# Half the denominators' matrix products, two additions on GpSimd, routing totals on TensorE

## The chip, the cores and the metric

The kernel runs on one core of a Trainium2 chip. The metric is the device time of one execution in microseconds: 3529.23 us, the median of three runs (3523.86 to 3530.86).

## The reference

The input x has 16 sequences of 512 rows of 256 numbers. It is normalised row by row (without a scale), and two layers start from that xn, each with a normalisation LN of its own that has scale and bias, and each with xn as its residual:

```
out = x + (xn + attention(xn)) + (xn + experts(xn))
attention: h = LN(xn); c_q = h @ w_down_q.T; c_kv = h @ w_down_kv.T           (256 -> 128)
           q, k, v = c @ w_up.T, 16 heads of 64; rotary turn of q and k
           softmax(q k^T / 8) v, all heads side by side @ w_out.T              (1024 -> 256)
experts:   scores = LN(xn) @ centroids.T for 8192 rows and 8 experts
           expert e takes the 1024 best rows that are not taken yet (e = 0..7)
           each expert: gelu(LN(row) @ w1 + b1) @ w2 + b2, written back to the row's place
```

The choice of rows is exact, so the scores and the 1024th best value of each expert are found without rounding.

## The kernel before

The program has three stages, one after the other: the layer norms and expert scores, the attention with the routing beside it, and the experts' feed-forward. Only the attention stage is changed (function attention_stage, from L253).

It handles the 16 sequences in turn; a hardware loop holds an even and an odd sequence and runs seven times, and the last two sequences are written out behind it. A sequence begins with V for all heads (values, L458) and then goes through eight pairs of heads (PAIRS), p = 0 to 7. Pair p does the scores of its own heads for four key tiles, and prepares later pairs: the row maxima of pair p+1 and the projections of pair p+2. At p = 4 the next sequence's rows are transposed, at p = 5 its latents are computed, and after the last pair 64 float32 products (out_pair, L540) project the output.

What passes between the engines in a pair:

- scores (L498) writes one key tile of both heads into one of two PSUM tiles of the ring; ScalarE takes the exponential from there into probs (exps, L670). There is no subtraction: the row maxima are part of the product.
- times_v (L513) multiplies a key tile of probs with V into at_out; denominators (L524) multiplies all four key tiles of probs with a matrix of ones into at_mixed. Float32 products count as two instructions each, so the denominators are 2 x 4 x 2 = 16 instructions per pair, on 64 of the 128 columns of the array, as are those of times_v.
- maxima (L478) writes the products of pair p+1 into one PSUM tile, at_maxima, four times; after each, VectorE reduces it (reduce, L857). maxima_rows (L494) transposes the result and VectorE writes it into qD (row_maxima, L870).
- project (L466) computes qA, qB, kA and kB of pair p+2 into the single tile at_mixed; VectorE multiplies each with cosine or sine (rotate, L861), and GpSimd adds the two halves (sum_q L981, sum_k L988).
- rounded and rounded_k (L650, L664) round q and k on ScalarE in eight casts, VectorE computes what the rounding left out (k_rest L846, q_rest L853), GpSimd does it for one head of q (q_rest, L976).
- VectorE transposes the denominators out of at_mixed (den_rows, L877), takes reciprocals and spreads them again (reciprocals, L883), and scales at_out (normalise, L889).

The tile at_mixed is shared: its uses are numbered in the order of x_order (L357), and each use waits until the one ahead has been read (semaphores x_full and x_read).

All engines carry out the order written in the functions body (L549 TensorE, L677 ScalarE, L896 VectorE, L1010 GpSimd). TensorE works one pair behind with V: in pair p it does key tiles 0 and 1 of pair p-1, scores 0 and 1, the denominators of pair p-1, maxima 0, qA, key tile 2, maxima 1, qB, scores 2, maxima 2, kA, key tile 3, maxima 3, scores 3, kB and the rows. Behind the eight pairs it projects six of them, finishes pair 7, and projects the last two.

Beside this the routing runs on VectorE, one step per pair (route_first at a pair's start, route_second at its end). Each expert needs 13 totals over the 128 partitions (SUMS); VectorE counts into cnt, and GpSimd sums over the partitions with a partition_all_reduce into tot (sum_partitions, L995). There are 13 for each of seven experts, 91 in all; the last two sequences have none.

Of the kernel before, what the change touches and what calls it, by code (L numbers as in the profile page):

```python
# [9 lines left out]
I32 = mybir.dt.int32  # L10
# [3 lines left out]
RADD = bass.bass_isa.ReduceOp.add  # L14

P = 128
S = 512
# [235 lines left out]
def attention_stage(nc, t, a, B):  # L253
# [18 lines left out]
    with ExitStack() as c:  # L272
# [3 lines left out]
        def sem(name):  # L276
# [37 lines left out]
        posi = sb("rt_posi", [P, NT], I32)  # L314
# [15 lines left out]
        rec_step = sem("rec_step")  # L330
        h32_ready, hhi_ready, hlo_ready = sem("h32_ready"), sem("hhi_ready"), sem("hlo_ready")
        c32_ready, chi_ready, clo_ready = sem("c32_ready"), sem("chi_ready"), sem("clo_ready")
        z_loaded, res_loaded, res_stored, reload = sem("z_loaded"), sem("res_loaded"), sem("res_stored"), sem("reload")
        rt_step, rt_asked, rt_count, rt_total, rt_list, rt_rows, rt_scattered = [
            sem("rt_" + n) for n in ("step", "asked", "count", "total", "list", "rows", "scattered")]
# [21 lines left out]
        def x_order(kind):  # L357

            order = []
            for p in range(PAIRS):  # L360
                order += [("den", p - 1)] if p else []
                order += [(w, p + 2) for w in ("qA", "qB", "kA", "kB")] if p + 2 < PAIRS or kind != "odd_last" else []
                order += [("list", j) for j in range(2) if LIST_AT.get((kind, j)) == p]
            return order + [("den", PAIRS - 1)]

        LIST_AT = {("odd", 0): 4, ("odd", 1): 5, ("even_last", 1): 0}
# [13 lines left out]
        ROUNDS = len(SHIFTS)  # L382
        SUMS = ROUNDS + 2
# [42 lines left out]
        def _(pe):  # L426
# [97 lines left out]
            def denominators(b, xs, p):  # L524
                pe.wait_ge(x_read, x_at(xs, ("den", p)))
                pe.wait_ge(ring_read, ring_at(b, "S", p, TQ - 1) + 1)
                for kt in range(TQ):
                    for head in range(2):
                        last = T.matmul(xb[head * DH:(head + 1) * DH], t["ones"][:, 0:DH], probs[:, p % 2, kt, head],  # L529
                                        start=(kt == 0), stop=(kt == TQ - 1))  # L530
                last.then_inc(x_full, 1)

# [16 lines left out]
            def body(i, odd, last_two):  # L549
# [3 lines left out]
                for p in range(PAIRS):  # L553
                    g = PAIRS * b + p
                    prev = (b, g - 1, p - 1)
# [11 lines left out]
                    if p:  # L567
                        times_v(*prev, 0)
                        times_v(*prev, 1)
                    scores(b, g, p, 0)  # L570
                    scores(b, g, p, 1)
                    if p:
                        denominators(b, xs, p - 1)
                    mxs(0)
                    proj("qA")
                    if p:
                        times_v(*prev, 2)
                    mxs(1)
                    proj("qB")
# [886 lines left out]
```

## Time and profile before

| what | value |
|---|---|
| median of the runs | 3529.23 us |
| the profiled execution, its own time | 3519.53 us |
| its span | 3517.5 us |
| TensorE busy | 3150.4 us, 90% |
| VectorE busy | 2330.2 us, 66% |
| ScalarE busy | 1471.8 us, 42% |
| GpSimd busy | 977.2 us, 28% |
| mean granted TensorE clock | 0.968 |
| the costliest group on TensorE | products with V, 520.6 us |
| the denominators' products | 466.9 us, 2048 instructions |

Busy time is what an engine's instructions cover; matrix products overlap each other's ends, so TensorE's busy time has its short waits partly covered. The page also names the chain that ended last; it begins only in the feed-forward stage, so it says nothing of the attention.

### The profile page before, as it was taken

Reading aid. Unit: us, or ns where it says so; the run is one execution under the profiler, and the core shown is the slowest. Engines: PE = TensorE matmul, PEld = TensorE weight load, DVE = VectorE, ACT = ScalarE, POOL = GpSimd, SP = SyncE. Lnnn points to the kernel's source line nnn. Section 1 sums busy time; section 2 is a strip of 40 time slices with the busy share of each in tenths; the row PEclk is TensorE's granted clock in tenths of the full one; section 3 lists DMA queues with packets and bytes.
Section 4 is the critical chain, followed back from the end, with each engine's and each line's share of the span. In section 5 each row is a group of like instructions: output and inputs, shape, how many; then the busy total and the mean of one; then the engine's idle time right before and its main releaser. Section 6 shows DMA issues by size and latency. Waiting matters only on the chain. (4 is left out here: it accounts for less than half of the span.)

```text
span 3517.5 us, 42077 instructions
## 1 busy us (share of the span) xinstructions
PE 3150.4 (90%) x13308; PEld 1782.4 (51%) x13308; DVE 2330.2 (66%) x3435; ACT 1471.8 (42%) x1959; POOL 977.2 (28%) x780
## 2 busy tenths in 40 slices
PE   4589998999999989999999899999999999698888
PEld 1244544454545444545454545454545454387777
DVE  4468585858575858585858576858585747366655
ACT  3444453535344535453535353535344444132222
POOL 2222221212131212221312131312221434354543
PEclk8689999999999999999999999999999999899999
DMA  6300000000000000000000000000000000323231
GB/s 221 131 1 7 13 7 13 7 13 7 13 7 13 7 13 7 13 7 13 7 13 7 13 7 13 7 13 7 13 7 12 7 13 1 93 81 104 79 105 37
DMA packets 77835, 100.94 MB, mean 29 GB/s; under 512 B 16688, under 2 KB 60592, under 8 KB 77360
## 3 DMA queue, kind: packets, MB, share of 16 engines
q1 hardware_dynamic: 67248, 72.97, 6.3%
q0 software_dynamic: 10368, 25.21, 2.2%
q8 instruction: 117, 1.92, 0.2%
q14 instruction: 102, 0.84, 0.1%
HBM read 64.57 MB, written 33.59 MB: 28 GB/s over the span
## 5 line engine op out<-in xcount | busy, mean ns | idle before, releaser
L675 ACT ACTIVATE at_probs<-at_ring 128x1024 f32<-128x1024 f32 x512 | 523.8, 1023 | 725.8 <-PE at_ring L509 722.7
L859 DVE TENSOR_REDUCE at_mx<-at_maxima 128x2 f32<-128x1024 f32 x512 | 621.0, 1213 | 47.0 <-PE at_maxima L491 34.2
L519 PE MATMUL at_out<-at_probs,at_V 128*64 128x512 f32 x2048 | 520.6, 610 | 11.3 <-DVE at_oT L894 11.3
L491 PE MATMUL at_maxima<-at_kA,at_qC 128*128 128x512 f32 x1024 | 379.6, 452 | 103.9 <-DVE at_kA L850 61.2
L529 PE MATMUL at_mixed<-at_probs,ones 128*64 128x512 f32 x2048 | 466.9, 598 | 0.0
L850 DVE TENSOR_TENSOR at_kA<-at_kr,at_kA 64x512 fp32r<-64x512 f32 x256 | 206.5, 806 | 335.4 <-ACT at_kA L662 325.2
L508 PE MATMUL at_ring<-at_qC,at_kA 128*128 128x512 f32 x1024 | 421.9, 412 | 1.4 <-ACT at_V L685 0.3
L986 POOL TENSOR_TENSOR at_qr<-at_rot 128x512 f32<-128x512 f32 x128 | 162.6, 1271 | 922.0 <-issue 604.4
L509 PE MATMUL at_ring<-at_qD,at_kB 72*128 72x512 f32 x1024 | 407.9, 398 | 0.0
L491 PEld LDWEIGHTS at_maxima<-at_kA,at_qC 128*128 128x128 f32 x1024 | 157.2, 191 | 453.6 <-DVE at_mx L859 226.5
L979 POOL TENSOR_TENSOR at_qD<-at_qr,at_qC 64x512 fp32r<-64x512 f32 x128 | 210.3, 1643 | 511.8 <-ACT at_kA L662 511.6
L881 DVE STREAM_TRANSPOSE at_den_t<-at_mixed 128x512 f32<-128x512 f32 x128 | 91.8, 717 | 386.1 <-PE at_mixed L529 384.0
L658 ACT CAST at_qC<-at_qr 64x512 fp32r<-64x512 f32 x256 | 158.0, 617 | 341.1 <-POOL at_qr L986 334.9
L529 PEld LDWEIGHTS at_mixed<-at_probs,ones 128*64 128x64 f32 x2048 | 137.1, 136 | 269.1 <-issue 269.1
L508 PEld LDWEIGHTS at_ring<-at_qC,at_kA 128*128 128x128 f32 x1024 | 194.8, 190 | 146.0 <-DVE at_qD L873 64.2
L544 PE MATMUL at_maxima<-at_wo,at_oT 128*128 128x256 f32 x1024 | 240.1, 394 | 30.2 <-DVE at_qD L873 30.2
L1240 PE MATMUL ff_ps_o<-ff_w,ff_hh 128*128 128x256 f32 x1536 | 210.5, 288 | 43.4 <-DVE ff_hh L1318 43.4
L685 ACT COPY at_V<-at_ring 128x1024 f32<-128x1024 f32 x64 | 64.9, 1015 | 430.6 <-PE at_ring L433 430.6
L544 PEld LDWEIGHTS at_maxima<-at_wo,at_oT 128*128 128x128 f32 x1024 | 196.6, 196 | 79.3 <-DVE at_qD L873 35.4
L1240 PEld LDWEIGHTS ff_ps_o<-ff_w,ff_hh 128*128 128x128 f32 x1536 | 201.9, 192 | 59.3 <-DVE ff_hh L1318 51.4
L519 PEld LDWEIGHTS at_out<-at_probs,at_V 128*64 128x64 f32 x2048 | 115.7, 135 | 222.1 <-issue 178.3
L509 PEld LDWEIGHTS at_ring<-at_qD,at_kB 72*128 72x128 f32 x1024 | 195.4, 191 | 39.4
(162 smaller groups left out, 4829.1 us busy)
## 6 DMA issues: line engine op xcount, KB each, us to landing
rows_scratch<-ln_zb SPq DMA_DIRECT2D x16, 1024.0 KB, 8.5
at_zr<-rows_scratch SPq DMA_DIRECT2D x32, 512.0 KB, 3.4
ff_raw<-in_w SPq DMA_DIRECT2D x16, 1024.0 KB, 8.2
ln_x<-in_x SPq DMA_DIRECT2D x16, 512.0 KB, 3.9
rows_scratch<-at_zr SPq DMA_DIRECT2D x16, 512.0 KB, 3.0
raw_wq<-in_wq SPq DMA_DIRECT2D x1, 1024.0 KB
raw_wk<-in_wk SPq DMA_DIRECT2D x1, 1024.0 KB
at_wo<-in_woT SPq DMA_DIRECT2D x1, 1024.0 KB
```

Source lines behind the costliest of these rows:

```text
L491: last = T.matmul(mb[:, i], qC[:, par, head, q * P:(q + 1) * P], kA[:, par, head], start=True, stop=True)
L508: T.matmul(slot[:, head], kA[:, par, head, keys], qC[:, par, head], start=True, stop=False)
L509: last = T.matmul(slot[:, head], kB[0:DH + MROWS, par, head, keys], qD[0:DH + MROWS, par, head], start=False, stop=True)
L519: last = T.matmul(po[head * DH:(head + 1) * DH], V[:, kt, h * DH:(h + 1) * DH], probs[:, p % 2, kt, head], start=(kt == 0), stop=(kt == TQ ...
L529: last = T.matmul(xb[head * DH:(head + 1) * DH], t["ones"][:, 0:DH], probs[:, p % 2, kt, head], start=(kt == 0), stop=(kt == TQ - 1))
L544: last = T.matmul(mb[:, q // 2, (q % 2) * D:(q % 2 + 1) * D], oT[:, p, q * P:(q + 1) * P], wo[:, p], start=(p == 0 and q % 2 == 0), stop=( ...
L675: A.activation(probs[:, p % 2, kt], ring[ring_local(b, "S", p, kt) % 2][:], ACT.Exp, scale=SCALE).then_inc(ring_read, 1)
L850: V_.tensor_tensor(kA[o, par, head], kr[s], kA[s, par, head].bitcast(F32), ALU.subtract).then_inc(alo_ready, 1)
L859: V_.tensor_reduce(mx[:, 2 * j:2 * j + 2], mb[:], AX.X, ALU.max, negate=True).then_inc(m_read, 1)
L979: G.tensor_tensor(qD[0:DH, p % 2, 0], qr[0:DH], qC[0:DH, p % 2, 0].bitcast(F32), ALU.subtract).then_inc(qlo_ready, 1)
L986: G.tensor_tensor(qr[:], rot[:, 0], rot[:, 1], ALU.add).then_inc(qr_ready, 1)
L1240: last = T.matmul(acc(q), xx, ww, start=(f == 0 and m == 0 and q % 2 == 0), stop=(f == NF - 1 and m == 2), skip_group_check=True)
```

## The change

The denominators use the sum of two key tiles: GpSimd adds key tiles 0 and 1 of probs into halves[0] and 2 and 3 into halves[1] (each 128x1024, both heads), and TensorE multiplies these two with ones instead of the four tiles. TensorE no longer works a pair behind: all scores of pair p are followed, at the pair's end, by its own key tiles 0 to 2, the denominators and key tile 3. The routing's totals are a product of ones with cnt on TensorE, through at_mixed, between kA and kB, which VectorE copies into tot. ScalarE does all eight casts ahead of the pair's first exponential; VectorE does both k rests and the q rest at the start of its pair, and normalises ahead of qB. To make room den_t shares its memory with rec, and posi with ge. All output pairs are projected together behind pair 7.

```diff
-        den_t = sb("den_t", [P, S])
+        halves = sb("halves", [P, 2, 2, S])
+        den_t = rec
@@ x_order
             for p in range(PAIRS):
-                order += [("den", p - 1)] if p else []
-                order += [(w, p + 2) for w in ("qA", "qB", "kA", "kB")] if ...
+                order += [(w, p + 2) for w in ("qA", "qB", "kA")] if ahead else []
+                order += [("total", p)] if kind in TOTALS and TOTALS[kind] + p < SUMS else []
+                order += [("kB", p + 2)] if ahead else []
                 order += [("list", j) ...]
+                order += [("den", p)]
+        TOTALS = {"even": 0, "odd": PAIRS}
@@ TensorE
-            def denominators(b, xs, p):
+            def denominators(b, xs, g, p):
                 pe.wait_ge(x_read, x_at(xs, ("den", p)))
-                pe.wait_ge(ring_read, ring_at(b, "S", p, TQ - 1) + 1)
-                for kt in range(TQ):
+                for half in range(2):
+                    pe.wait_ge(halves_added, 2 * g + half + 1)
                     for head in range(2):
-                        last = T.matmul(xb[...], t["ones"][:, 0:DH], probs[:, p % 2, kt, head], ...)
+                        last = T.matmul(xb[...], t["ones"][:, 0:DH], halves[:, half, head], ...)
+            def total(xs, e, p):
+                k = TOTALS[xs[1]] + p
+                width = CANDS if 1 <= k <= ROUNDS else 1
+                pe.wait_ge(x_read, x_at(xs, ("total", p)))
+                pe.wait_ge(rt_count, SUMS * e + k + 1)
+                T.matmul(xb[:, 0:width], t["ones"][:], cnt[:, 0:width], start=True, stop=True).then_inc(x_full, 1)
@@ TensorE body, the new order of a pair
+   scores 0, scores 1, mxs(0), proj("qA"), mxs(1), scores 2, proj("qB"), mxs(2), scores 3, proj("kA"),
+   total, mxs(3), proj("kB"), maxima_rows, [transpose_z | latents], [earlier],
+   times_v 0, 1, 2, denominators, times_v 3
-                for p in range(PAIRS - 2):
-                    out_pair(b, p)
-                (times_v, denominators of the last pair)
-                for p in (PAIRS - 2, PAIRS - 1):
+                for p in range(PAIRS):
                     out_pair(b, p)
@@ ScalarE body
                         rounded(g + 1, p + 1, 0, done)
+                        rounded(g + 1, p + 1, 1, None)
+                        rounded_k(p + 1)
                     exps(b, g, p, 0)
-                        rounded(g + 1, p + 1, 1, None)
                     exps(b, g, p, 1)
-                        rounded_k(p + 1)
@@ VectorE body, the new order of a pair
+   route_first, k_rest 0, k_rest 1, q_rest, den_rows, red(0), turn("qA"), reciprocals, red(1), normalise,
+   turn("qB"), red(2), turn("kA"), take_total, red(3), turn("kB"), row_maxima, route_second
+            def take_total(xs, p):
+                n = x_at(xs, ("total", p))
+                dve.wait_ge(x_full, n + 1)
+                V_.tensor_copy(tot[:], xb[:, 0:CANDS]).then_inc(x_read, 1)
@@ GpSimd body: q_rest, add_half 0, sum_q, add_half 1, sum_k
-            def sum_partitions(e, j):
-                G.partition_all_reduce(tot[:, 0:width], cnt[:, 0:width], P, RADD).then_inc(rt_total, 1)
+            def add_half(b, xs, g, p, half):
+                pool.wait_ge(ring_read, ring_at(b, "S", p, 2 * half + 1) + 1)
+                if half == 0 and not (isinstance(g, int) and g == 0):
+                    pool.wait_ge(x_full, (x_at(xs, ("den", p - 1)) if p else xs[0] - 1) + 1)
+                G.tensor_tensor(halves[:, half], probs[:, p % 2, 2 * half], probs[:, p % 2, 2 * half + 1],
+                                ALU.add).then_inc(halves_added, 1)
```

## Rows read from the trace of the kernel before

**Rows 1.** Busy time of each engine (count), granted clock, DMA: the attention stage.
```profile
110.00:3020.00 2910.00, 2685.75 (x10631) 1395.88 (x10630) 1995.20 (x2931) 1297.25 (x1705) 722.07 (x576) 0.98 0.03 11
```
**Rows 2.** The residual addition of each sequence, and the last two sequences' stretches.
```profile
L942 DVE TENSOR_TENSOR at_zr<-at_zr,at_maxima x16: 1220/1221/1223, 372.4 to 3034.8; 128x1024 f32<-128x1024 f32 x16
2697.53:2874.73 177.20, 167.67 (x665) 87.50 (x664) 108.68 (x138) 80.41 (x105) 64.73 (x55) 0.98 0.04 10
2874.73:3034.76 160.03, 151.37 (x607) 76.53 (x605) 90.49 (x113) 71.22 (x92) 58.51 (x54) 1.00 0.03 7
```
**Rows 3.** VectorE in order of time (start, duration, idle before): a steady pair.
```profile
2937.73 0.72 DVE L881 STREAM_TRANSPOSE at_den_t<-at_mixed 128x512 f32<-128x512 f32 x1 [4.37 <-PE at_mixed L529]
...
2941.25 0.71 DVE L887 STREAM_TRANSPOSE at_rec<-at_rec_col 128x512 f32<-128x512 f32 x1
2941.88 1.19 DVE L859 TENSOR_REDUCE at_mx<-at_maxima 128x2 f32<-128x1024 f32 x1
2942.99 0.68 DVE L867 TENSOR_TENSOR at_rot<-at_mixed,at_sin 128x512 f32<-128x512 f32 x1
...
2955.89 0.72 DVE L881 STREAM_TRANSPOSE at_den_t<-at_mixed 128x512 f32<-128x512 f32 x1 [4.37 <-PE at_mixed L529]
```
**Rows 4.** TensorE in order of time: a sequence's end and the next one's head.
```profile
1063.93 0.40 PE L508 MATMUL at_ring<-at_qC,at_kA 128*128 128x512 f32 x1
...
1064.86 0.39 PE L431 MATMUL at_mixed<-at_cl,at_wk 128*128 128x512 f32 x1
...
1067.85 10.63 PE L544 MATMUL at_maxima<-at_wo,at_oT 128*128 128x256 f32 x48 [2.02 <-DVE at_qD L873]
1078.40 2.80 PE L519 MATMUL at_out<-at_probs,at_V 128*64 128x512 f32 x12
1081.03 3.60 PE L529 MATMUL at_mixed<-at_probs,ones 128*64 128x512 f32 x16
1084.46 1.03 PE L519 MATMUL at_out<-at_probs,at_V 128*64 128x512 f32 x4
...
1088.94 0.58 PE L431 MATMUL at_ring<-at_wv,at_cl 128*128 128x512 f32 x1
...
1094.88 0.47 PE L508 MATMUL at_ring<-at_qC,at_kA 128*128 128x512 f32 x1
...
1098.62 0.73 PE L491 MATMUL at_maxima<-at_kA,at_qC 128*128 128x512 f32 x2 [1.43 <-DVE at_kA L850]
...
1108.06 0.27 PE L496 MATMUL at_maxima<-ident,at_mx 128*8 128x128 f32 x1
```
**Rows 5.** Groups by line: busy us, mean ns, idle before.
```profile
L675 ACT ACTIVATE at_probs<-at_ring 128x1024 f32<-128x1024 f32 x512 | 523.8, 1023 | 725.8 <-PE at_ring L509 722.7
L662 ACT CAST at_kA<-at_kr 64x512 fp32r<-64x512 f32 x256 | 157.9, 617 | 18.4 <-POOL at_kr L993 15.7
L1170 POOL TENSOR_TENSOR ff_rows<-ff_rows,ff_b 128x1024 f32<-128x1024 f32 x16 | 38.4, 2403 | 0.4
L538 PE MATMUL at_mixed<-at_rt_work,ones 128*128 128x64 f32 x30 | 5.8, 275 | 0.0
```
**Rows 6.** GpSimd in order of time: the sum behind an all-reduce.
```profile
1051.36 1.26 POOL L986 TENSOR_TENSOR at_qr<-at_rot 128x512 f32<-128x512 f32 x1 [7.78 <-issue]
```
**Rows 7.** VectorE and GpSimd at once, in order of time.
```profile
1205.79 1.22 DVE L873 TENSOR_TENSOR at_qD<-at_maxima,at_own 8x1024 fp32r<-8x1024 f32 x1
1205.84 1.29 POOL L993 TENSOR_TENSOR at_kr<-at_rot 128x512 f32<-128x512 f32 x1 [3.10 <-DVE at_rot L867]
...
1210.24 2.39 POOL L974 TENSOR_TENSOR at_cl<-at_h,at_cl 128x1024 fp32r<-128x1024 f32 x1 [3.11 <-ACT at_cl L648]
1210.37 2.35 DVE L807 TENSOR_TENSOR at_rt_avail<-at_rt_avail,at_rt_work 128x64 f32<-128x64 f32 x1
```
**Rows 8.** Windows, columns as in the first group: a sequence's head, another shortly behind.
```profile
1098.60:1108.30 9.70, 7.69 (x31) 5.08 (x31) 8.21 (x10) 6.05 (x9) 1.59 (x2) 1.00 0.00 1
1640.00:1660.00 20.00, 18.29 (x66) 9.40 (x65) 16.98 (x26) 10.17 (x14) 4.64 (x4) 0.90 0.00 1
```

More of the change, by code:

```diff
@@ L333, in attention_stage @@
         z_loaded, res_loaded, res_stored, reload = sem("z_loaded"), sem("res_loaded"), sem("res_stored"), sem("reload")
-        rt_step, rt_asked, rt_count, rt_total, rt_list, rt_rows, rt_scattered = [
-            sem("rt_" + n) for n in ("step", "asked", "count", "total", "list", "rows", "scattered")]
+        rt_step, rt_count, rt_list, rt_rows, rt_scattered = [
+            sem("rt_" + n) for n in ("step", "count", "list", "rows", "scattered")]
         start = sem("start")
@@ L522, in times_v @@
                     last.then_inc(pv_full, 1)
-            def denominators(b, xs, p):
+            def denominators(b, xs, g, p):
                 pe.wait_ge(x_read, x_at(xs, ("den", p)))
-                pe.wait_ge(ring_read, ring_at(b, "S", p, TQ - 1) + 1)
-                for kt in range(TQ):
+                for half in range(2):
+                    pe.wait_ge(halves_added, 2 * g + half + 1)
                     for head in range(2):
-                        last = T.matmul(xb[head * DH:(head + 1) * DH], t["ones"][:, 0:DH], probs[:, p % 2, kt, head],
-                                        start=(kt == 0), stop=(kt == TQ - 1))
+                        last = T.matmul(xb[head * DH:(head + 1) * DH], t["ones"][:, 0:DH], halves[:, half, head],
+                                        start=(half == 0), stop=(half == 1))
                 last.then_inc(x_full, 1)
+            def total(xs, e, p):
[4 more added lines that the diff above has]
+                T.matmul(xb[:, 0:width], t["ones"][:], cnt[:, 0:width], start=True, stop=True).then_inc(x_full, 1)
             def earlier(xs, e, j):
@@ L596, in body @@
                             earlier(xs, i, j)
+                    for kt in range(TQ - 1):
+                        times_v(b, g, p, kt)
+                    denominators(b, xs, g, p)
+                    times_v(b, g, p, TQ - 1)
                 g = PAIRS * b + PAIRS - 1
                 pe.wait_ge(m_rows, g + 1 if last else g + 2)
-                for p in range(PAIRS - 2):
-                    out_pair(b, p)
-                for kt in range(TQ - 1):
-                    times_v(b, g, PAIRS - 1, kt)
-                denominators(b, xs, PAIRS - 1)
-                times_v(b, g, PAIRS - 1, TQ - 1)
-                for p in (PAIRS - 2, PAIRS - 1):
+                for p in range(PAIRS):
                     out_pair(b, p)
@@ L914, in body @@
                         k_rest(g + 1, p + 1, 0)
+                        k_rest(g + 1, p + 1, 1)
+                        q_rest(g + 1, p + 1)
                     if p:
@@ L923, in body @@
                     red(1)
+                    if p:
+                        normalise(b, last, g - 1, p - 1)
                     turn("qB")
-                    if nxt:
-                        q_rest(g + 1, p + 1)
                     red(2)
                     turn("kA")
+                    if ("total", p) in X[xs[1]]:
+                        take_total(xs, p)
                     red(3)
-                    if p:
-                        normalise(b, last, g - 1, p - 1)
                     turn("kB")
@@ L1018, in body @@
                         q_rest(g + 1, p + 1)
-                    if not last_two and PAIRS * odd + p < SUMS:
-                        sum_partitions(i, PAIRS * odd + p)
+                    add_half(b, xs, g, p, 0)
                     if ahead:
                         sum_q(x_at(xs, ("qB", p + 2)), g + 2)
+                    add_half(b, xs, g, p, 1)
                     if ahead:
```

52 lines of the change are left out of this document (20 added, 32 removed).

## The prediction

> **What bounds the kernel now.** I read the busy time by stage first, then the groups of instructions, then TensorE's and VectorE's instructions in order of time. The attention stage takes 2910 of 3517.5 us, TensorE busy 92% of it, VectorE 69%, ScalarE 45%, GpSimd 25% [rows 1]. A sequence takes 178.9 us: the residual add that ends each runs 16 times, from 372.4 to 3034.8; the last two intervals are 177.2 and 160.0, and (3034.8 - 372.4 - 337.2)/13 = 178.9 [rows 2].
>
> TensorE is busy, yet much of a pair goes at VectorE's pace. The maxima have one PSUM tile and the projections another, so both ping-pong between the engines. A steady pair runs from one transpose of the denominators to the next, 2937.73 to 2955.89, 18.16 us; from the first reduction to the last rotation VectorE has no gap, then it idles 4.37 us until TensorE has made the 16 half-width products of the denominators [rows 3]. So a pair is a lockstep of some 10.6 us, which VectorE sets, and then a block that TensorE sets.
>
> TensorE's slots, start to start [rows 4]: one key tile of scores 0.93 (four products), so one projection (three) 0.70; one maxima 0.57, its 0.73 of busy time less the 0.17 by which a product's end lies behind its slot (0.40 against 0.23); three key tiles times V 2.63, a fourth by itself 0.96 (1.03 less what it shares with the next), the denominators 3.43, six output pairs 10.55, the values 5.94. For a hand-over between engines I add 0.06.
>
> **The change, part by part.** Half the denominators' products go: 3.43/2 = 1.72 us per pair, 128 x 1.72 = 220 us if TensorE alone counted. But the products with V, and the denominators, now stand in one block behind the lockstep instead of partly inside it (before, key tiles 2 and 3 ran between maxima, 1.9 us, where TensorE would otherwise have waited for VectorE). So a timetable of a changed pair is needed. Time 0 is its first score product.
>
> TensorE: scores 0 and 1 to 1.98 (0.1 for the change of tile shape), maxima 0 at 1.98, its end 2.71, projection qA to 3.25. VectorE: reduction 0 at 2.76 to 3.98, rotation qA to 4.70, reciprocal and transpose to 5.61, reduction 1 at 5.53 to 6.72, normalise to 7.35, rotation qB to 7.95, reduction 2 to 9.10 (a reduction 1.19, or 1.22 from standstill; 0.63 start to start behind the transpose; a rotation 0.68, which I take for the normalise too, as both are passes over 128x512 [rows 3]). TensorE beside it: maxima 1 waits for reduction 0 and runs 4.03 to 4.60, scores 2 to 5.54, qB to 6.24, maxima 2 waits to 6.78, scores 3 to 8.29, kA to 8.99, its end 9.17; rotation kA 9.20 to 9.90.
>
> Now the routing's total. It stands between kA and maxima 3 and shares the PSUM tile, so it waits for rotation kA: 9.95. It is two instructions (a float32 product counts as two: 30 for 15 calls) of at most 0.275 us [rows 5]; I take 0.3 us of slot and 0.45 to the end. Maxima 3 then starts at 10.25 and ends 10.98, reduction 3 runs 11.03 to 12.25, the transpose of the maxima's rows comes at 12.30. Without a total, maxima 3 starts at 9.15, kB at 9.95, reduction 3 at 9.93 to 11.15, the rows at 11.20. A total thus costs 1.1 us of TensorE's time; GpSimd's reduction that it replaces was not on this path. Its bounds: 0 (if the hand-overs fit into another wait) and 1.5.
>
> Then the block: rows 0.3, key tiles 0 to 2 2.63, denominators 1.72, key tile 3 0.96, change of shape 0.15 twice: 12.30 + 5.8 = 18.1 us with a total, 17.0 without.
>
> What must be hidden in it. (a) GpSimd's sums. A 128x1024 addition takes 2.40 us there [rows 5], one form of the same size; I take that, with 2.3 as lower bound and 4.9 (twice) as upper. The exponentials take 1.02 [rows 5]: exponential 1 ends at 3.2, sum 0 runs to 5.65; exponential 3 starts at 8.5, sum 1 runs 9.6 to 12.0. The denominators ask at 15.3 (14.2 without a total): 2 to 3 us of slack, so zero, and even at 4.9 us only 0.3 in a pair without total. Queued behind sum 0 is qr's sum (can start at 8.0), behind sum 1 kr's (rotation kB ends 12.85): nothing late. (b) kr at 14.1 feeds six of ScalarE's eight casts (the first two need qr alone), 0.62 each [rows 5]: kA of head 0 at 14.8, of head 1 at 16.7, kB done 17.9. Exponential 0 of the next pair can start at 19.2 at the earliest, so moving three casts ahead of it costs nothing. (c) VectorE: row maxima to 14.1, routing 2.1, both k rests and the q rest to 18.2, then the denominators' transpose to 18.9. Reduction 0 of the next pair waits for TensorE until 18.1 + 2.76 = 20.9: 2.0 us of slack; with a port collision of 1.1 (below) 0.9 left. (d) the all-reduce leaves GpSimd. The sum behind it started 7.78 us late with no wait that the profile shows [rows 6]; that is its true price, and it delays kr, ScalarE's casts and the k rests, though only part of this reached TensorE; I count no gain for it beyond the timetable.
>
> Sequence heads. There ScalarE begins its casts only when V is copied. Before, maxima 0 waited 1.43 us for the k rest, at 1098.62, 3.7 us behind the first scores at 1094.88, and the rows came at 1108.06 [rows 4]. Now both k rests and the q rest stand before reduction 0: it starts at about 101.2 on that clock instead of 99.4, and exponential 0 is behind all eight casts, at 101.0. Carried through the same steps the head pair takes 21.2 us with a total, 20.1 without; before, 13.2 to the rows, 0.2, and its V and denominator block of 7.0: 20.4. A loss of 0.8 per sequence. At the other end the 2.02 us stall ahead of the output pairs [rows 4] goes, since VectorE's row maxima are now covered by the block.
>
> **The sum.** A sequence: values 5.9, head 21.2, seven pairs, z transposes and latents with their gaps 4.4, outputs 64 x 0.22 = 14.1 and 0.4. Even sequences, seven pairs with a total: 126.7, in all 172.8 (rounded up 0.1). Odd ones, four with and three without: 72.4 + 51.0, routing's longer steps beside GpSimd's rests 0.5, its two list products 0.5: 170.6. Two: 343.4 against 2 x 178.9 = 357.8, 14.4 less, seven times: 101. The last but one (no totals): 5.9 + 20.1 + 119.0 + 4.4 + 14.5 + 0.8 = 164.7 against 177.2 [rows 2]: 12.5. The last: pairs 1 to 5 85.0, pair 6 without projections 16, pair 7 10.6, with values, head and outputs 151.6, plus 1.5 for its waits: 153 against 160.0 [rows 2]: 7. In all 120 us. The feed-forward stage and the front are untouched. The profiled execution took 3519.5, the median of the runs is 3529.2, 9.7 more: 3519.5 - 120 + 9.7 = 3409, I say 3410.
>
> **VectorE and GpSimd on one port.** A 128x64 subtraction of VectorE took 2.35 us beside GpSimd's 2.39 us subtraction [rows 7], an eighth of a rotation's numbers, which take 0.68 [rows 3]; row maxima with an input in PSUM took their usual 1.22 beside GpSimd's 1.29 [rows 7]. In this timetable the two sums fall at 3.2 to 5.7 and 9.6 to 12.0, where VectorE's reductions, rotations and normalise read PSUM; two-input SBUF work stands at 14.1 to 18.2, beside GpSimd's q rest as before. The Trainium skill (SBUF — State Buffer, Who interferes with whom) says that such a VectorE instruction and a GpSimd one that reads SBUF shut each other out for a whole instruction; the rows agree. By that rule alone moving 4.8 us per pair to GpSimd could cost VectorE up to 128 x 4.8 = 614 us; by the rows it costs only what overlaps.
>
> **Rivals.** (1) The transpose of the reciprocals, SBUF to SBUF, at 4.9 to 5.6, is shut out by sum 0. It would start at 5.7, and reduction 1 and all behind it come 0.8 later: 128 x 0.8 = 102, 3512. Against: the transpose of the denominators is never stretched, but it reads PSUM. (2) The totals cost nothing: 91 x 1.1 = 100 less, 3310. For: TensorE has other small waits to absorb them; against: they sit on the tile over which both engines step. (3) VectorE's queue, not TensorE, closes the pair: casts, collisions and rests together run 0.5 over their slack, 128 x 0.5 = 64: 3474. (4) The other side: TensorE's granted clock. Fewer products and more short waits, 2.4 us of 10.3 in the lockstep; in one stretch just behind a sequence head the clock was 0.90 [rows 8]. A pair holds 14.9 us of TensorE slots; at mean clock c it costs 128 x 14.9 x (1/c - 1), which eats the 120 us at c = 0.94; at 0.92 it is 166, 46 slower, 3575. Against: the lockstep of a head pair, with TensorE busy 7.69 of 9.70 us, ran at 1.00 [rows 8].
>
> **Chances.** Forecast 62% (its own range 3370 to 3450), (1) 11%, (2) 13%, (3) 5%, (4) 8%, that the change does not do what it says 1%. The range 3340 to 3515 leaves out (4), half of (2) and a little of (1), 17%. A measurement tells 0.2%, 7 us, from no change. Faster 0.89: the forecast, (2), (3) and nearly all of (1). Slower 0.08: (4). Same 0.03.
>
> **What would show it.** Denominators as 8 instructions at 1.7 us; pairs of 18.1 us with a total, 17.0 without; maxima 3 waiting for a total; the denominators' products never waiting for GpSimd; heads longer by 0.8; no wait ahead of the outputs; reciprocal transposes at 0.71. Wrong if those are stretched (1), if pairs with and without a total are alike (2), if reduction 0 starts right behind the denominators' transpose (3), if the clock in attention is under 0.95 (4).

## The result: 3402.03 us, 3.6% faster

The changed kernel took 3402.03 us (median of four runs, 3401.11 to 3405.41), beside 3528.2 us for the kernel before: a ratio of 0.9645 (95% interval 0.9629 to 0.9662). The forecast was 3410.

The changed kernel's page and, for the last three lines, its views by line: the span, the engines' busy time, and the groups (busy us, mean ns of one, idle time before them and who ended it) that answer to [rows 2], [rows 3], [rows 4] and [rows 5].
```profile
span 3400.0 us, 40779 instructions
PE 2886.4 (85%) x12466; PEld 1801.7 (53%) x12466; DVE 2308.9 (68%) x3526; ACT 1463.6 (43%) x1959; POOL 1518.0 (45%) x945
...
L1012 POOL TENSOR_TENSOR at_halves<-at_probs 128x1024 f32<-128x1024 f32 x256 | 608.4, 2377 | 546.6 <-ACT at_probs L678 393.6
...
L870 DVE TENSOR_REDUCE at_mx<-at_maxima 128x2 f32<-128x1024 f32 x512 | 618.8, 1209 | 110.8 <-PE at_maxima L496 110.6
...
L534 PE MATMUL at_mixed<-at_halves,ones 128*64 128x512 f32 x1024 | 241.6, 592 | 0.0
...
L763 DVE TENSOR_TENSOR at_rt_ge<-at_rt_v,at_rt_cand 128x448 f32<-128x448 f32 x77 | 100.9, 1311 | 2.6
L899 DVE STREAM_TRANSPOSE at_rec<-at_rec_col 128x512 f32<-128x512 f32 x128 | 91.0, 711 | 4.4
L954 DVE TENSOR_TENSOR at_zr<-at_zr,at_maxima x16: 1221/1222/1223, 367.4 to 2913.6; 128x1024 f32<-128x1024 f32 x16
```
The denominators are 1024 instructions instead of 2048, an addition takes the 2.4 us that was assumed, and TensorE never waits for one long enough to show. The transposes of the reciprocals kept their 711 ns, in all 128 cases. The last residual addition comes at 2913.6 instead of 3034.8 [rows 2]: attention gained 121.2 us, where 120 were forecast. The feed-forward stage, which is the same code, took 486.4 us instead of 482.7 and gave 3.7 back; in the traces of the variants below it took 479 to 487. The 2.0 us that TensorE waited ahead of each sequence's output products, 30.2 us in 15 places [rows 4], are gone in all of them.

A steady pair of the changed kernel, in order of time (start, duration, operation, idle before it). Its first score product is at 1272.58.
```profile
1274.57 0.63 PE L496 MATMUL at_maxima<-at_kA,at_qC 128*128 128x512 f32 x2
1275.95 2.39 POOL L1012 TENSOR_TENSOR at_halves<-at_probs 128x1024 f32<-128x1024 f32 x1 [4.99 <-ACT at_probs L678]
1276.52 0.73 PE L496 MATMUL at_maxima<-at_kA,at_qC 128*128 128x512 f32 x2 [0.52 <-DVE at_mx L870]
1277.38 0.71 DVE L899 STREAM_TRANSPOSE at_rec<-at_rec_col 128x512 f32<-128x512 f32 x1
1279.33 0.73 PE L496 MATMUL at_maxima<-at_kA,at_qC 128*128 128x512 f32 x2 [0.45 <-DVE at_mx L870]
1281.73 0.69 DVE L878 TENSOR_TENSOR at_rot<-at_mixed,at_cos 128x512 f32<-128x512 f32 x1 [0.21 <-PE at_mixed L438]
1282.55 0.38 PE L544 MATMUL at_mixed<-at_rt_cnt,ones 128*128 128x7 f32 x2 [0.86 <-DVE at_rot L878]
1282.79 0.71 PE L496 MATMUL at_maxima<-at_kA,at_qC 128*128 128x512 f32 x2
1284.82 0.33 PE L501 MATMUL at_maxima<-ident,at_mx 128*8 128x128 f32 x1 [0.63 <-DVE at_mx L870]
1285.08 4.38 PE L524 MATMUL at_out<-at_probs,at_V 128*64 128x512 f32 x12
1289.30 1.88 PE L534 MATMUL at_mixed<-at_halves,ones 128*64 128x512 f32 x8
```
From the first score product the four maxima stand at 1.99, 3.94, 6.75 and 10.21 us, the total at 9.97 and the rows at 12.24. The forecast's timetable had 1.98, 4.03, 6.78, 10.25, 9.95 and 12.30. In a pair without a total maxima 3 stands at 8.98 and the rows at 11.04, where the timetable had 9.15 and 11.20. The total waits 0.86 us for rotation kA. The reciprocal's transpose runs in the middle of a GpSimd addition and isn't stretched. The block behind the rows took 5.5 us where it ran at the full clock. This pair is one of the exceptions: twelve products with V took 4.38 us, where they take 2.79 at the full clock.

The granted clock, in windows with the columns of [rows 1]: the attention stage, and that block.
```profile
110.00:2910.00 2800.00, 2435.24 (x9844) 1421.95 (x9844) 1980.34 (x3026) 1289.13 (x1705) 1262.72 (x741) 0.96 0.04 11
...
1285.00:1289.30 4.30, 4.30 (x14) 1.29 (x15) 4.06 (x9) 2.49 (x5) 2.52 (x2) 0.61 0.02 4
```
It was 0.96 over the stage, before 0.98 [rows 1], and 0.61 in that block.

From first scores to first scores a pair takes 17.74 us with a total (forecast 18.1) and 16.55 without (17.0). The exceptions are the heads (22.8 on average in the first 14 sequences, forecast 21.2), the even sequences' second pair (18.4), one pair of 19.4 in ten of the 16 sequences, and, for the next sequence's transposes and latents and the routing's longer steps, pairs 4 and 5 (18.7 and 21.4 in even sequences, 19.1 and 20.2 in odd ones) and pair 6 of the odd ones (17.2).

### The profile page after: what moved, and what is told of

Its sections match the earlier page's. It is cut to its first block and busy times, and to the rows that moved or that the text cites. A ratio compares the mean times of both kernels' runs of the same rounds, so it can differ in the third digit from the quotient of the medians.

```text
span 3400.0 us, 40779 instructions
## 1 busy us (share of the span) xinstructions
PE 2886.4 (85%) x12466; PEld 1801.7 (53%) x12466; DVE 2308.9 (68%) x3526; ACT 1463.6 (43%) x1959; POOL 1518.0 (45%) x945
## 5 line engine op out<-in xcount | busy, mean ns | idle before, releaser
L1012 POOL TENSOR_TENSOR at_halves<-at_probs 128x1024 f32<-128x1024 f32 x256 | 608.4, 2377 | 546.6 <-ACT at_probs L678 393.6
L524 PE MATMUL at_out<-at_probs,at_V 128*64 128x512 f32 x2048 | 507.3, 618 | 0.0
L991 POOL TENSOR_TENSOR at_qD<-at_qr,at_qC 64x512 fp32r<-64x512 f32 x128 | 184.6, 1442 | 461.6 <-ACT at_kA L665 461.4
L861 DVE TENSOR_TENSOR at_kA<-at_kr,at_kA 64x512 fp32r<-64x512 f32 x256 | 193.1, 754 | 245.4 <-ACT at_kA L665 227.2
L496 PEld LDWEIGHTS at_maxima<-at_kA,at_qC 128*128 128x128 f32 x1024 | 171.4, 198 | 294.4 <-DVE at_mx L870 165.3
L524 PEld LDWEIGHTS at_out<-at_probs,at_V 128*64 128x64 f32 x2048 | 139.8, 141 | 250.6 <-issue 233.5
L665 ACT CAST at_kA<-at_kr 64x512 fp32r<-64x512 f32 x256 | 157.9, 617 | 264.8 <-POOL at_kr L1005 262.8
L534 PE MATMUL at_mixed<-at_halves,ones 128*64 128x512 f32 x1024 | 241.6, 592 | 0.0
L557 PE MATMUL at_maxima<-at_wo,at_oT 128*128 128x256 f32 x1024 | 225.3, 381 | 0.0
L878 DVE TENSOR_TENSOR at_rot<-at_mixed,at_cos 128x512 f32<-128x512 f32 x256 | 177.0, 691 | 55.7 <-PE at_mixed L438 50.1
```

Of the source, the lines that this page charges most:

```text
L496: last = T.matmul(mb[:, i], qC[:, par, head, q * P:(q + 1) * P], kA[:, par, head], start=True, stop=True)
L524: last = T.matmul(po[head * DH:(head + 1) * DH], V[:, kt, h * DH:(h + 1) * DH], probs[:, p % 2, kt, head], start=(kt == 0), stop=(kt == TQ ...
L557: last = T.matmul(mb[:, q // 2, (q % 2) * D:(q % 2 + 1) * D], oT[:, p, q * P:(q + 1) * P], wo[:, p], start=(p == 0 and q % 2 == 0), stop=( ...
L861: V_.tensor_tensor(kA[o, par, head], kr[s], kA[s, par, head].bitcast(F32), ALU.subtract).then_inc(alo_ready, 1)
L991: G.tensor_tensor(qD[0:DH, p % 2, 0], qr[0:DH], qC[0:DH, p % 2, 0].bitcast(F32), ALU.subtract).then_inc(qlo_ready, 1)
L1012: G.tensor_tensor(halves[:, half], probs[:, p % 2, 2 * half], probs[:, p % 2, 2 * half + 1], ALU.add).then_inc(halves_added, 1)
```

## The experiments

They put single parts of the change into the old kernel, take single parts out of the new one, and move what looked costly. "New order" is the changed one, with V and the denominators in one block behind the lockstep. Unless something else is said, a variant computes all that the kernel computes. The ratios are against the kernel before on the same chip, whose median was 3523 to 3529 us; differences between medians below are thus good to some 5 us. Where they go is read from the traces: each pair from its first score product to the next pair's. Medians:

| order | totals on | denominators | us |
|---|---|---|---|
| old | GpSimd | four tiles (before) | 3529 |
| old | GpSimd | two sums | 3886 |
| old | TensorE | four tiles | 3571 |
| old | TensorE | two sums | 3462 |
| new | TensorE | four tiles | 3596 |
| new | TensorE | two sums (after) | 3402 |
| new | GpSimd | two sums | 3866 |

The eighth combination, the new order with the all-reduce and four tiles, was not run. By these medians halving the denominators gains 194 us in the new order and 109 in the old one with the totals on TensorE, and costs 357 in the old one with the all-reduce.

**The new order without the sums (a_four).** GpSimd's additions go, TensorE multiplies four tiles again.
```diff
-                for half in range(2):
-                    pe.wait_ge(halves_added, 2 * g + half + 1)
+                pe.wait_ge(ring_read, ring_at(b, "S", p, TQ - 1) + 1)
+                for kt in range(TQ):
```


> The changed kernel with the denominators made from the four key tiles again, 16 instructions, and no additions on GpSimd; the order of all engines and the totals on TensorE stay. If TensorE's slots in the block set the pair's end, each pair grows by 1.72 us: 128 x 1.72 = 220, 3402 + 220 = 3622 us, slower than the kernel before (3528). If instead the new order or the totals brought the gain and the halved products were hidden anyway: within 30 us of 3402.

Measured: 3595.94 us, ratio 1.021 (1.0178 to 1.0242). Pairs took 19.45 with a total and 18.25 without, 1.71 and 1.70 more than in the changed kernel, as the slots had it. In the trace the attention stage grew by 204.5 us, not 220: the heads grew by 1.7 too, but pair 5 by 1.1 in even and 1.6 in odd sequences, pair 6 of the odd ones by 1.0, and the places where the changed kernel has its pairs of 19.4 by less. The feed-forward stage happened to be 7.5 us shorter. Halving the denominators is worth 194 us here, and what else the change does costs some 70 us against the kernel before (72 on the same chip).

**The old order with the sums alone (b_halves).** Both additions are put behind GpSimd's sum of q; the totals stay on GpSimd.
```diff
                         sum_q(x_at(xs, ("qB", p + 2)), g + 2)
+                    add_half(b, xs, g, p, 0)
+                    add_half(b, xs, g, p, 1)
```


> The kernel before, its order unchanged, with the halved denominators alone: GpSimd adds the two halves behind qr's sum, TensorE makes 8 instructions. The all-reduce stays on GpSimd. In the run with it the all-reduce showed 5.9 to 6.3 us of idle time ahead of it and 7.0 to 7.7 behind it, so each total holds GpSimd for about 14 us; with 4.8 + 4.3 us of other sums that is 23 us in each of the 91 pairs with a total, against 18.6 before, and 16.5 instead of 18.2 in the other 37: 3524 + 420 - 63 = 3880 us. If only the order of the changed kernel made the all-reduce expensive: 3524 - 128 x 1.7 = 3306.

Measured: 3886.4 us, ratio 1.101 (1.0989 to 1.103), where 3880 were expected. The waits by releaser (us in total, times, longest):
```profile
POOL at_qr L989 <- issue: 589.7, 81, 9.1
...
PE at_mixed L531 <- POOL at_halves L1010: 278.9, 165, 4.7
```
GpSimd can't do both in the time of a pair: TensorE waits 279 us for the sums, and 590 us of GpSimd's idle time stand ahead of qr's addition, with no wait that the profile shows.

**The new order with the all-reduce (a_allred).** The opposite cut: everything of the change except that TensorE sums the counts.
```diff
-                order += [("total", p)] if kind in TOTALS and TOTALS[kind] + p < SUMS else []
...
+                    if not last_two and PAIRS * odd + p < SUMS:
+                        sum_partitions(i, PAIRS * odd + p)
                     add_half(b, xs, g, p, 0)
```


> The changed kernel with the totals summed by GpSimd's partition_all_reduce again, behind the q rest; the halves stay on GpSimd. TensorE's lockstep loses the total (1.19 us per pair, 108 in all). If the all-reduce holds GpSimd for 8.5 us, as the 7.78 us of unexplained idle time behind it say, GpSimd has 1.8 + 8.5 + 2 x 2.4 + 2 x 1.3 = 17.7 us of work per pair and becomes the bound at what the pair takes now: 3400, within 15. If it holds GpSimd only for the 0.5 us of its row: 3402 - 108 = 3294.

Measured: 3866.35 us, ratio 1.0976 (1.0953 to 1.0998); pairs 1 to 3 took 21.8 to 24.6 us, the heads 27 to 29. The expectation was wrong by 466 us, because it took the 7.78 us of [rows 6] for the all-reduce's whole price. GpSimd in order of time, then the two waits (us in total, times, longest):
```profile
1467.61 0.49 POOL L1021 PARTITION_ALL_REDUCE at_rt_tot<-at_rt_cnt  x1 [6.15 <-issue]
1475.20 2.34 POOL L1013 TENSOR_TENSOR at_halves<-at_probs 128x1024 f32<-128x1024 f32 x1 [7.11 <-issue]
...
POOL at_halves L1013 <- issue: 568.2, 80, 7.7
POOL at_rt_tot L1021 <- issue: 472.2, 80, 6.7
```
One all-reduce shows as 0.49 us, with 6.15 us idle ahead of it and 7.11 us behind it. From the instruction ahead to the instruction behind it holds GpSimd for 13.8 us; over all 91 the mean is 13.5. The kernel before has the same gaps, 13.5 us on average. The row of [rows 6] and the one ahead of it in that trace:
```profile
1042.84 0.74 POOL L1000 PARTITION_ALL_REDUCE at_rt_tot<-at_rt_cnt  x1 [5.93 <-DVE at_rot L867]
1051.36 1.26 POOL L986 TENSOR_TENSOR at_qr<-at_rot 128x512 f32<-128x512 f32 x1 [7.78 <-issue]
```
So the gap ahead was there to be read, but in 71 of the 91 cases the profile puts it down to VectorE, and only the one behind stood mostly without a releaser. The Trainium skill (GPSIMD Engine Reference, 2.1 Instruction dispatch) tells of a code load of about 6 us, with no visible instruction, at the first call of a freshly loaded GpSimd routine. The 6.15 us are of that size, and here each of the 91 all-reduces pays such a gap, not the first alone; whether code is loaded these rows don't show.

**The old order with the totals alone (b_total).** Denominators as before; the total takes the same place, between kA and maxima 3.
```diff
+                    if ("total", p) in X[xs[1]]:
+                        total(xs, i, p)
                     mxs(3)
```


> The kernel before, its order unchanged, with the totals alone moved to TensorE (between key tile 3 of V and maxima 3, which covers the wait for rotation kA). TensorE pays 0.3 us in 91 pairs, and these lose the 0.4 us that they took above 18.17 when GpSimd's all-reduce delayed kr: 3524, within 15. If the all-reduce was hidden completely, 27 slower: 3551; if the total costs what it costs in the changed kernel, 1.2 us: 3633.

Measured: 3571.36 us, ratio 1.0117 (1.0098 to 1.0136). I had expected the total to hide in the old order, where key tile 3 stands ahead of it. TensorE's row:
```profile
1168.54 0.38 PE L542 MATMUL at_mixed<-at_rt_cnt,ones 128*128 128x7 f32 x2 [0.68 <-DVE at_rot L890]
```
It waits 0.68 us for rotation kA all the same, and a pair takes 19.15 us instead of 18.17. That is 91 x 0.98 = 89 us; the kernel lost 42 against the before of 3529, so by the difference some 46 us came back with the all-reduce. The forecast had counted no gain for it. The traces put it a little differently: the heads grew by 2.2 us on average (15.9 to 18.1), more than a total costs, and the granted clock over the first 16 us of the first three was 0.79; the other pairs grew by some 27 us together instead of 77 x 0.98 = 75, so 48 came back there.

**The old order with both (b_both).** The edits of b_halves and b_total together; it tells what the new order itself is worth.


> The kernel before, its order unchanged, with both: halves on GpSimd and totals on TensorE. If the gain is the halved products, and the new order of the changed kernel is not needed for it, a pair takes 18.17 - 1.72 = 16.5 us and 0.3 more with a total: 3524 - 220 + 27 - 36 (the all-reduce's delays) = about 3300 us, faster than the changed kernel (3402). If the old order needs the room (GpSimd's sums beside VectorE's k rest and q rest, which read two SBUF tiles, in the lockstep): 1 us more per pair, 3430.

Measured: 3461.99 us, ratio 0.9815 (0.9794 to 0.9836), far above the expectation. A steady pair without a total takes 16.47 us, with one 18.0: about what the new order gives. Attention is nevertheless 58 us longer than in the changed kernel. About half of that lies at the sequences' ends and heads taken together (3.0 us per odd sequence, 1.3 per even one); the stall of 2.0 us ahead of the outputs, 30.2 us in all, is back. In odd sequences pairs 4 and 5 take 20.7 to 21.5 us, where the changed kernel takes 19.1 and 20.2: 22 us. The wait of the weight load for the rest of k, in the view of waits (total, times, longest):
```profile
PEld at_maxima L496 <- DVE at_kA L875: 196.8, 112, 3.2
```
In the kernel before the same wait comes to 140.1 us, in the changed kernel to 25.9. The old order has the rests of k and q inside the lockstep, so a late VectorE holds up TensorE there; that the additions and the routing's long steps make it late is my reading, no run takes them apart.

**The total moved behind the lockstep (a_total_late).** New order; the total goes behind key tile 0 of V, and VectorE reads it behind the row maxima.
```diff
+                    times_v(b, g, p, 0)
+                    if ("total", p) in X[xs[1]]:
+                        total(xs, i, p)
...
-                    for kt in range(TQ - 1):
+                    for kt in range(1, TQ - 1):
```


> The changed kernel with each routing total moved out of the lockstep: TensorE makes it behind the first key tile of V, VectorE reads it behind the row maxima. In the trace pairs with a total take 17.74 us and without 16.55. If the 1.19 us are the wait for rotation kA and the late maxima 3, moving it leaves about 0.4 of it: 91 x 0.8 = 73 less, 3329 us, pairs of 16.9. If the lockstep has other waits that take its place: 3402, within 10.

Measured: 3335.07 us, ratio 0.9467 (0.9451 to 0.9483). A pair with a total takes 17.00 us instead of 17.74. What the total cost was mostly its place, three hand-overs on the one shared tile, and not its two instructions. The ten pairs of 19.4 us are gone too (some 17 us), while in odd sequences pairs 5 and 6 grew by 0.9 and 1.1 (14 us).

**The head pair in the old order (a_head).** Only at p = 0 the second head's casts stand behind the exponentials again, and the second k rest and the q rest behind the reductions.
```diff
-                        rounded(g + 1, p + 1, 1, None)
-                        rounded_k(p + 1)
+                    if nxt and p:
+                        rounded(g + 1, p + 1, 1, None)
+                        rounded_k(p + 1)
```


> The changed kernel with the head pair of each sequence (p = 0) in the old order on ScalarE and VectorE: exponential 0 behind three casts, reduction 0 behind one k rest. The head takes 22.9 us, of which 2.2 are a wait of TensorE for reduction 0, followed by 4.5 us at half clock that cost another 2. If the low clock follows from that wait: heads of about 20.3, 16 x 2.5 = 40 less, 3362 us, and no half-speed products behind the second maxima. If the low clock comes anyway: only the wait goes, 16 x 0.8 = 13 less, 3389.

Measured: 3362.82 us, ratio 0.9549 (0.9533 to 0.9565); heads of 20.2 us on average, as expected. But the half-speed products were expected to go everywhere, and did so in part: ten heads took 19.5 to 20.1 us, six took 20.8 to 21.8, and the granted clock over the first 16 us of those six was 0.85 to 0.89, against 1.00 in the others looked at.

**The head's wait filled (a_fill).** Nine products without use are added into at_out where TensorE waits in the head.
```diff
+                    if p == 0:
+                        pe.wait_ge(o_done, g + O0)
+                        for _ in range(9):
+                            T.matmul(po[:], qC[:, 0, 0, 0:P], kA[:, 0, 0], start=True, stop=True)
                     mxs(1)
```


> The changed kernel with nine products without use (into the PSUM tile of the output, which the pair overwrites later) in each head pair, in the 2.2 us in which TensorE waits for reduction 0. They add no result and should end as the wait ends. If the low clock of the following 4.5 us (products at 0.43 instead of 0.23 us) comes from that wait, it goes: the head takes about 20.9 instead of 22.9 us, 16 x 1.9 = 30 less, 3372. If the clock falls for another reason: 3402 or a little more.

First the changed kernel's head: TensorE's waits in order of time, then busy us (count) of TensorE, its weight loads, VectorE, ScalarE and GpSimd in two stretches of 5 us, with the granted clock, the DMA share and GB/s.
```profile
1235.04 0.74 PE L496 MATMUL at_maxima<-at_kA,at_qC 128*128 128x512 f32 x2 [1.40 <-DVE at_kA L861]
...
1238.67 1.22 PE L496 MATMUL at_maxima<-at_kA,at_qC 128*128 128x512 f32 x2 [2.21 <-DVE at_mx L870]
...
1236.00:1241.00 5.00, 2.79 (x9) 1.87 (x8) 4.19 (x5) 3.22 (x5) 1.71 (x2) 0.61 0.00 0
1241.00:1246.00 5.00, 4.53 (x14) 3.24 (x12) 2.50 (x4) 2.14 (x3) 2.11 (x3) 0.71 0.00 0
```
The same head with the filling, in the same two views:
```profile
1224.45 2.23 PE L586 MATMUL at_out<-at_kA,at_qC 128*128 128x512 f32 x9
1226.82 0.73 PE L496 MATMUL at_maxima<-at_kA,at_qC 128*128 128x512 f32 x2
...
1224.00:1229.00 5.00, 4.86 (x21) 3.55 (x20) 4.34 (x5) 3.85 (x6) 1.71 (x2) 1.00 0.00 0
```
Measured: 3370.1 us, ratio 0.9561 (0.9536 to 0.9585). Behind the wait of 2.21 us the clock was 0.61 and 0.71, so for much of this time the lower of its two levels (1.2 and 2.4 GHz), and the maxima took 1.22 us instead of 0.73. With nine useless products in the gap it was 1.00, the head took 20.5 us, as did 13 others of the 16 within 0.2 us (two took 21.6 and 22.1), and the kernel 32 us less, as expected. So at these heads the low clock came with the wait. Single pairs of 19.4 us remained, so the head's wait is not their cause.

Nor is such a wait needed for a slow head. In the kernel before TensorE waits 1.4 us ahead of maxima 0 of a head and at most 0.62 ahead of maxima 1. Two of its heads, in windows with the columns of [rows 1]:
```profile
377.88:393.88 16.00, 12.55 (x48) 7.45 (x49) 11.36 (x17) 9.95 (x13) 2.28 (x2) 1.00 0.10 33
1450.94:1466.94 16.00, 13.49 (x42) 8.54 (x43) 9.70 (x12) 9.95 (x13) 2.27 (x2) 0.79 0.10 33
```
Five of its 16 heads ran at 0.79 and took 17.0 to 18.6 us, the others 15.3 to 15.6. In the changed kernel maxima 1 ran at half speed in all 16.

**Each addition made twice (a_double).** GpSimd's slack, measured.
```diff
+                                ALU.add).then_inc(first_sum, 1)
+                pool.wait_ge(first_sum, 2 * g + half + 1)
+                G.tensor_tensor(halves[:, half], probs[:, p % 2, 2 * half], probs[:, p % 2, 2 * half + 1],
                                 ALU.add).then_inc(halves_added, 1)
```


> The changed kernel with each of GpSimd's two additions made twice, one behind the other: 9.6 instead of 4.8 us per pair. By the timetable sum 1 then ends at 9.6 + 4.9 = 14.5, the denominators ask at 14.9 with a total and 13.8 without, and kr comes 1.5 us later, which VectorE's slack of 2 us takes. So 3402 and at most 128 x 0.5 = 64 more, 3466. If GpSimd's additions were close to the path already (no slack), 128 x 2.4 = 307 more, 3709.

Measured: 3480.38 us, ratio 0.9875 (0.9854 to 0.9897), 14 us above the most that was expected. Steady pairs with a total stay at 17.75 us. Of the 79 us that attention grew, 36 lie in the last two sequences, which have no totals: their steady pairs take up to 18.7 instead of 16.55. Most of the rest lies in the even sequences' second pair (up to 21.1 instead of 18.4) and the odd ones' pairs 4 and 5 (21.4 and 21.1 instead of 19.1 and 20.2); the odd ones' pair 6, without a total, grew by 0.3. ScalarE and TensorE at the end of a pair of 18.7 us and the start of the next, in order of time:
```profile
2905.19 1.08 PE L534 MATMUL at_mixed<-at_halves,ones 128*64 128x512 f32 x4 [0.90 <-POOL at_halves L1015]
2906.39 0.62 ACT L665 CAST at_kA<-at_kr 64x512 fp32r<-64x512 f32 x1 [4.72 <-POOL at_kr L1005]
2910.91 0.50 PE L436 MATMUL at_mixed<-at_cl,at_wq 128*128 128x512 f32 x1 [1.24 <-DVE at_rec L893]
```
Such a pair has both losses, 0.90 + 1.24 = 2.14 us. The denominators wait 0.90 us for their second sum. And kr, queued behind that sum, is late; the cast waits for it, then VectorE's rests are late, and with them the transpose that frees the mixed tile, for which TensorE waits 1.24 us. In pairs with a total the cast waits as long (4.75 us) and TensorE loses nothing. The slack is real at 2.4 us per addition and gone at twice that in the pairs without a total, at the sums themselves and at kr.

**Total late and old head together (a_both).** Both edits above.


> The changed kernel with both amendments that the first runs showed: totals behind the first key tile of V, and the head pair in the old order. If their gains (67 and 39 us) are of different places, they add up: 3402 - 106 = 3296. If the low clock at the heads comes back once the pairs are shorter: up to 25 more, 3320.

Measured: 3294.89 us (3293.59 to 3297.12), ratio 0.9338 (0.9321 to 0.9355), as expected. TensorE around a total, in order of time:
```profile
1272.32 1.08 PE L523 MATMUL at_out<-at_probs,at_V 128*64 128x512 f32 x4
1273.32 0.39 PE L543 MATMUL at_mixed<-at_rt_cnt,ones 128*128 128x7 f32 x2
1273.64 1.94 PE L523 MATMUL at_out<-at_probs,at_V 128*64 128x512 f32 x8
```
No wait stands ahead of it. The heads take 19.1 to 20.4 us (18.8 in the last sequence). This version computes all that the others do and is faster than both kernels, by 6.6% and by some 3%.

**The old order with the same amendments (b_best).** b_both, with key tiles 0 and 1 of V at their own pair's end and the total behind them.
```diff
-                    if p:
-                        times_v(*prev, 0)
-                        times_v(*prev, 1)
                     scores(b, g, p, 0)
...
+                    times_v(b, g, p, 0)
+                    times_v(b, g, p, 1)
+                    if ("total", p) in X[xs[1]]:
+                        total(xs, i, p)
```


> The order of the kernel before with halves and totals as in the run with both, and two moves: key tiles 0 and 1 of V stand at the end of their own pair, and the total behind them, read behind the row maxima. Against that run (3462): pairs with a total lose 1.0 of their 1.5 us, 91 less, and the 2 us ahead of the output pairs are covered, 30 less: 3341. It would be ahead of the changed order with both amendments (3295) only if its heads and odd sequences came out 3 us shorter, which I do not expect.

Measured: 3396.0 us (3380.43 to 3397.62), ratio 0.9639 (0.9618 to 0.9659), again above the expectation. Steady pairs are as good as the best, 17.03 and 16.46 us. But beside a_both pairs 1, 5 and 6 of the even sequences take 20.0, 22.8 and 19.1 us instead of 17.3, 20.4 and 17.3, and pairs 4 to 6 of the odd ones some 20.5, 21.7 and 19.7 instead of 18.9, 21.1 and 18.3. Three instructions of one such pair, in order of time, and the wait's total:
```profile
1141.44 2.39 POOL L999 TENSOR_TENSOR at_hs<-at_h,at_hs 128x1024 fp32r<-128x1024 f32 x1
1141.88 2.10 DVE L807 TENSOR_TENSOR_SCAN at_rt_work<-at_rt_work 128x64 f32<-128x64 f32 x1
1147.19 0.73 PE L495 MATMUL at_maxima<-at_kA,at_qC 128*128 128x512 f32 x2 [1.89 <-DVE at_kA L872]
...
PEld at_maxima L495 <- DVE at_kA L872: 225.3, 112, 3.6
```
A scan over 64 numbers took 2.10 us beside GpSimd's 2.39 (before, all 15 scans took 0.29), and TensorE waited 1.89 us for the rest of k behind it. In b_both the scans took 0.29 to 0.61 and its odd pairs were long too, so the scan is not the whole cause. With the same amendments the new order is 101 us ahead (3295 against 3396). In a_both the wait for the rest of k is 31.7 us, so the rests outside the lockstep are the likely reason; but the two kernels also differ in where the denominators, the last key tiles, the casts and GpSimd's sums stand, and no run moves the rests alone.

## Why the prediction was right, and where it was not

**Right: the lockstep's timetable**, each step within 0.1 us with a total and 0.2 without; 1.72 us of slot for the halved denominators (1.71 and 1.70 by a_four); rival (1), the stretched reciprocal transpose, did not come (711 ns); GpSimd's sums were hidden; the wait ahead of the outputs went; the attention stage gained 121.2 us against 120. A total costs 1.19 us against 1.1 (17.74 less 16.55), so rival (2) fell. It could be had almost free, at 0.45 us in a_both (17.00 less 16.55), but only from another place.

**The sum came out right because errors cancelled.** Too high were the pairs: 77 with a total were 0.36 us shorter than forecast, 35 without 0.45, some 44 us together. The step "change of shape 0.15 twice" and the other allowances in the block of 5.8 us were mis-sized; it took 5.5. Too low were the heads (about 26 us), ten pairs at half clock (10 x 1.68 = 17) and the even sequences' second pairs (7 x 0.7 = 5), some 48 us together. Smaller ones went both ways: values and outputs were 0.6 us per sequence shorter than forecast (9 us), transposes, latents and the routing's longer steps some 5 us longer in all. That the total error was 1 us of 120 is luck.

**Mis-sized: the head pair.** Forecast 21.2 us, measured 22.8. The step carried the lockstep through and left out the clock. The wait for the first reduction grew from 0.62 to 2.21 us, and what came behind it ran at 0.61 and 0.71. With the wait filled the head took 20.5, less than forecast. The forecast had read the clock at one head, at 1.00 [rows 8], where five of the 16 in the same trace ran at 0.79. This is rival (4) in part: attention's granted clock was 0.96 instead of 0.98 [rows 1], half way to the 0.94 at which that rival would have eaten the gain. Filling the wait gave some 30 us, the old head order some 40.

**Wrong: the all-reduce's "true price" of 7.78 us, and "no gain".** It holds GpSimd 13.8 us, nearly half of that ahead of it, where the forecast didn't look. In the old order its going gave back some 46 to 48 us; in the new one it is the condition for the rest: with it the kernel takes 3866 us.

**Half right: the slack.** With 4.9 us per addition the forecast had 0.3 us of loss in pairs without a total. The doubled additions cost the odd sequences' pair 6 just that, but the steady pairs of the last two sequences up to 2.15 us: 0.90 at the denominators, which the forecast had followed, and 1.24 by way of kr, which it followed at 2.4 us only.

**Open.** Why single steady pairs fall to half clock. The twelve products with V of the pair shown (4.38 us, at a clock of 0.61 in that stretch) had only waits of 0.86 us and less ahead of them in that pair, and filling the head's wait did not remove such pairs. They occur in the new order with the total inside the lockstep (also in a_four, a_head and a_fill), and none among the steady pairs of a_total_late and a_both, which have it behind, nor among those without a total in the changed kernel's last two sequences. That narrows the place, but shows no cause.

## What to carry to other kernels

Where two engines step over one single-buffered tile, an inserted item costs its hand-overs rather than its work: put it where one of the engines runs alone. Before loading an engine further, add up the idle time on both sides of its custom operations, whatever releaser the profile names for it, since the short row between may be the smallest part of their price. Before taking a clock from one place of a trace, look at all places of its kind. And price a new wait of TensorE twice, once as the wait and once as the slower clock behind it.

## What the runs showed of the hardware

- A partition all-reduce on GpSimd between ordinary additions: 0.49 us on its row, 6.15 us idle ahead and 7.11 behind, 13.5 us on average from neighbour to neighbour in all 91 cases, before and in a_allred. Two float32 instructions of TensorE with ones did the same sum in 0.38 us.
- A wait of 2.21 us behind which TensorE's granted clock was 0.61 and then 0.71 in stretches of 5 us, and 1.00 with the wait filled; and 0.79 over the first 16 us of five of the 16 heads of the kernel before, without a wait of that length.
- VectorE's comparison of two inputs in SBUF (128x448) took 1311 ns on average in the changed kernel and 710 before. How busy GpSimd is does not decide it: without the additions (a_four) the mean is 1310, with the additions doubled (a_double) 625. What it meets, and which starts first, does: of the 77 in the changed kernel 28 ran alone at 625 ns, and 49 started behind GpSimd's q rest and took 1702; in a_double 39 met a GpSimd instruction that started after them, and all took 625. One of the 49, in order of time:
```profile
1287.43 1.26 POOL L991 TENSOR_TENSOR at_qD<-at_qr,at_qC 64x512 fp32r<-64x512 f32 x1 [0.73 <-ACT at_kA L665]
1287.49 1.69 DVE L763 TENSOR_TENSOR at_rt_ge<-at_rt_v,at_rt_cand 128x448 f32<-128x448 f32 x1
```
  The transpose within SBUF took 711 ns in every case. The Trainium skill (SBUF — State Buffer, Who interferes with whom) says that a VectorE instruction with two inputs in SBUF contends with a GpSimd instruction that reads SBUF; the comparison's numbers agree.
